# Nine TensorE products of a tile of ones ahead of the first product of the inputs

**Trace summary.** The page is one execution under the profiler, slowest core; times in us unless marked ns, Lnnn a source line. Parts: engine busy times, 40 slices in busy tenths (PEclk is TensorE's granted clock), DMA queues, the critical chain, the costliest instruction groups (busy, mean ns, idle before and its releaser), DMA issues. The chain is left out here.

```text
span 733.9 us, 16019 instructions
## 1 busy us (share of the span) xinstructions
PE 612.8 (83%) x5807; PEld 452.6 (62%) x5807; DVE 567.3 (77%) x1443; ACT 455.8 (62%) x1129; POOL 409.7 (56%) x400
## 2 busy tenths in 40 slices
PE   7999678678786887878788878989999999998875
PEld 4333356476564665646667777777677767676555
DVE  3432999999999999999999999556666666666654
ACT  2434788988989999989969885343333343333221
POOL 0641599997999979999999897100110111201120
PEclk9999899979999899998898999999999999999977
DMA  9102134322243222423132231000000000000000
GB/s 369 67 0 79 43 93 147 97 59 72 94 144 97 62 70 86 139 84 90 58 101 80 84 96 44 2 3 2 2 3 6 2 6 6 2 6 2 6 4 8
DMA packets 21423, 44.40 MB, mean 60 GB/s; under 512 B 2400, under 2 KB 3552, under 8 KB 20960
## 3 DMA queue, kind: packets, MB, share of 16 engines
q1 hardware_dynamic: 21344, 43.37, 18.6%
HBM read 42.31 MB, written 1.05 MB: 59 GB/s over the span
## 5 line engine op out<-in xcount | busy, mean ns | idle before, releaser
L1211 PE MATMUL PS<-cf,hC 128*128 128x128 f32 x1024 | 142.3, 284 | 29.6 <-DVE hC L1395 13.8
L1211 PEld LDWEIGHTS PS<-cf,hC 128*128 128x128 f32 x1024 | 121.7, 148 | 52.8 <-POOL hC L1368 22.0
L1148 PEld LDWEIGHTS PS<-hp,Wh 128*128 128x128 bf16 x2540 | 78.6, 96 | 67.6 <-DVE hp L1887 66.8
L1368 POOL TENSOR_TENSOR hC<-p,Crow 128x1024 f32<-128x1024 f32 x43 | 101.6, 2365 | 16.2 <-DVE p L1408 15.9
L1148 PE MATMUL PS<-hp,Wh 128*128 128x48 f16 x2540 | 92.1, 184 | 19.7 <-DVE hp L1887 16.3
L1851 ACT ACTIVATE gt<-PS 128x32 f32<-128x32 f32 x128 | 25.3, 198 | 132.8 <-PE PS L1148 125.1
L1338 POOL TENSOR_TENSOR mid<-dtu,Brow 128x1024 f32<-128x1024 f32 x43 | 103.0, 2398 | 7.8 <-DVE dtu L601 5.6
L1408 DVE TENSOR_TENSOR_SCAN p<-PS,mid 128x1024 f32<-128x1024 f32 x44 | 100.1, 2281 | 3.5 <-POOL mid L1338 1.5
L1408 DVE TENSOR_TENSOR_SCAN p<-mid,PS 128x1024 f32<-128x1024 f32 x42 | 95.3, 2276 | 3.2 <-ACT mid L1290 1.6
L1290 ACT ACTIVATE PS<-dt,Aneg 128x512 f32<-128x512 f32 x130 | 84.2, 681 | 8.9 <-DVE p L1408 4.2
L1305 ACT ACTIVATE p<-dtuT,p 128x256 f32<-128x256 f32 x190 | 82.2, 498 | 2.7 <-PE PS L1234 2.3
(11 more groups left out here) (352 smaller groups left out, 1263.4 us busy)
## 6 DMA issues: line engine op xcount, KB each, us to landing
Crow<-rows_bc SPq DMA_DIRECT2D x66, 256.0 KB, 3.2
Brow<-rows_bc SPq DMA_DIRECT2D x65, 256.0 KB, 3.5
p<-pack SPq DMA_DIRECT2D x1, 4133.0 KB, 16.5
cb<-conb SPq DMA_DIRECT2D x1, 1184.0 KB, 18.9
p<-pack SPq DMA_DIRECT2D x1, 1024.0 KB, 7.3
p<-pack SPq DMA_DIRECT2D x1, 528.5 KB, 3.8
rows_bc<-dtr SPq DMA_DIRECT2D x4, 128.0 KB, 3.1
y<-res SPq DMA_DIRECT2D x8, 64.0 KB, 1.6
```

The source lines that it names most:

```text
L1148: mm = eng.matmul(into(g, WIDE), Wh3[:, i, g * 128:(g + 1) * 128], hp[:, (t - 1) % 2, part, :], start=False, stop=True, skip_group_check=True)
L1211: mm = eng.matmul(PS[:, YB[q], at:at + 128], hC[g % RING][:, h, (2 * q + b) * 128:(2 * q + b + 1) * 128], ident, start=(n == 0 and at == 0 ...
L1368: eng.tensor_tensor(hC[g % RING], hst[g % RING], Crow[:, j % CROWS, :].unsqueeze(1).to_broadcast([128, 2, HALF]), ALU.mult)\
```

**Old kernel.**

| what | value |
|---|---|
| median time | 733.4 us |
| the profiled execution | 735.63 us, span 733.9 us |
| busy: PE / DVE / ACT / POOL | 612.8 / 567.3 / 455.8 / 409.7 us |
| the tile of ones, written by POOL | 0.72 us, for 0.20 us |
| first load issued by SyncE | 0.72 us |
| granted clock of the profile's rows, 0 to 50 us | 1.00 |
| PE busy, 0 to 12 / 36 to 40 / 40 to 50 us | 7.05 / 4.00 / 10.00 us |
| PE's first wait | 4.9 us, for DVE's weighted condition (L958) |

**Reference program.**

```python
x = x + bidirectional_mamba(cond_moe(x, cond))        # layer 0; then a tanh RNN and a ternary product
x = x + gated_recall(lstm(x, cond))                    # layer 1; then wavelets and a second mixture
# cond_moe:
#   scores = sigmoid([x, cond] @ router_W); the two best of 8 experts, by scores + bias
#   weights = scores of those two, normalised
#   out = (shared(x) + sum_e weights[e] * expert_e(x)) / 3     # shared: silu(x w1) * (x w3) @ w2
```

**Change tried.** Between the wait for the tile of ones and the wait for the weighted condition TensorE gets nine float32 products of the tile of ones with itself, 128 x 128 x 128, written into columns 0 to 127 of bank 7. Nothing reads them; the later product into that bank starts afresh.

```diff
         def moe_pe(eng):
 
             eng.wait_ge(pads, 1)
+            for i in range(9):
+                eng.matmul(PS[:, 7, 0:128], ones[:, :], ones[:, :], start=True, stop=True, skip_group_check=True)
             eng.wait_ge(f_cond, 1)
             eng.matmul(PS[:, 0, 0:8 * E], ones[:, :], cw[:, :, :], start=True, stop=False,
                        skip_group_check=True)
```

**Effect.** The edit hardly moved the run time (-0.36%).

The median after is 731.75 us (20 executions), beside 734.3 us for the kernel before in executions of the same session (20). The ratio is 0.9964, with a 95% interval of 0.9948 to 0.9981. The profiled executions took 733.14 us (span 731.4) and 735.63 us (span 733.9).

The account below looks back on a forecast made before the run. The start was taken as bound by a chain from first load through router and expert choice to the first multiplication. With the early clock step, six chances in ten, near 731.5 us, otherwise near 733.5; predicted 732.0, between 730.7 and 734.2 us.

Parts of the forecast that it names:

- The head is bound by a chain: Kernel start: first load, VectorE's weighting at 4.57 us, router logits, expert choice from 9.22 us, first unit's multiplication at 14.52 us.
- the gain of the head lasts: Behind the first multiplication TensorE is busy nearly throughout, so the 1.9 us gained at the start should last to the end.
- The 18 passes take 3.9 us: Ahead of the router: added passes run from about 1.1 to near 5.0 us, delaying the first product 0 to 0.4 us.
- The clock may rise earlier: Ahead of the router: TensorE's step from 1.2 to 2.4 GHz comes by 5 us, about six chances in ten.
- An early step: Router: 16 passes take 1.8 us, not 3.53, and the ones product about 0.2 us less; logits some 1.9 us sooner.
- The change removes nothing: Wait ahead of the router: the change only adds 18 passes of 128 columns, about 3.9 us at the lower level.
- The strongest way to a slower end: Before the first multiplication: no step, 0.4 us delay, idle TensorE falls back, costing two to three microseconds: 736 us; slower 0.07.
- 732.0 us: Whole kernel: predicted time, with chances 0.24 of faster by over 0.3%, 0.69 within 0.3%, 0.07 slower.
- clock term: Router at kernel start: the gain from TensorE's clock rising by 5 us, put at some 1.9 us.

**Why the prediction held in its time and missed half of the cause.**

The main cause of the 2.5 us is twofold. About half is TensorE's clock in the head: with everything behind the first eight units left out, the nine products took the median from 40.30 to 38.97 us, that is 1.33 us. In the full kernel no trace of these products shows the early rise; that most of its executions have it is inferred from this. About the other half comes from 36 more instructions in TensorE's program, which moved a fetch of that program out of the flight of a row load for which POOL had waited 0.98 us: in the traces before and after, VectorE's scans came 1.0 us earlier from there on. With products of 8 columns in place of 128, the same instructions gave 732.72 us beside 733.89 us, ratio 0.9974 (0.9956 to 0.9992), that is 1.17 us, or 0.6 to 3.2 us by the interval; that the weight loads among them raised the clock early in executions without a trace isn't excluded. The measured medians differ by 734.3 - 731.75 = 2.55 us; that 1.33 and 1.17 us add up to nearly this is closer than the interval warrants. With 18 and 72 small instructions, where that wait was gone as well, the medians fell by only 0.73 and 0.50 us, and their ratios don't exclude 1.

- *The head is bound by a chain through the router's products, VectorE's choice of experts and the first multiplication.* Right. Where the router's products ended sooner, the multiplication moved as much: by 1.15 us with the nine products in the shortened kernel (14.31 to 13.16 us), and by 1.39 us with nine bf16 products of 512 columns in the full kernel, where unit products of 512 columns behind the router ran at 1.2 GHz for some three microseconds and cost nothing. That the gain of the head lasts was right too: 1.38 us of the 1.39 were there in the scan near 105 us.
- *The 18 passes take 3.9 us and delay the first product by 0 to 0.4 us.* Right. They stand at 0.98 us, 4.21 us in all, and the first product stood at 4.98 us and not at 4.95 us in the full kernel's traces, at 4.99 us and not at 4.74 us in the shortened kernel's.
- *The clock may rise earlier, in about six executions of ten.* Right in kind: in the shortened kernel five executions of six were 1.2 to 1.6 us under the median without the products and one was not. The profiled execution of the full kernel was one of the others: its 16 router passes took 3.53 us as before. The Trainium skill, "TensorE: Matmul & The Clock Gate", section "What's actually happening", says that the point of transition varies between runs of one kernel. The times of the shortened kernel with the products agree, five at 38.66 to 39.07 us and one at 40.35 us; no kernel here has two traces to show it.
- *An early step is worth 1.9 us.* This term was too large: 1.33 us by the medians. The step was taken to come by 5 us; in the trace that shows it in the shortened kernel it came inside the router's passes, which took 2.26 us and not 1.8 us, and the first of the router's products had been delayed by 0.25 us. With nine bf16 products of 512 columns, 3.50 us in all, the passes took 1.90 us.
- *The change removes nothing and only adds 18 passes into a wait.* This step failed. It looked at engines' time and not at the program as data. The instructions moved a 16 KB fetch of TensorE's program from 96.52 to 91.57 us. At 96.52 us it lay in the flight of a 256 KB row load, which took 5.16 us and kept POOL, which had no slack there, waiting 0.98 us; ahead of it the load took 3.61 us and nobody waited. With only 4 more instructions the fetch stayed in the load's flight, POOL waited 0.54 us and the time was that of before, 733.90 beside 734.15 us. With 72 another load was hit and POOL waited 0.69 us for it, but there it had slack, and VectorE's scan came no later. The Trainium skill, "Runtime: NRT & Kernel Launch", section "Instruction fetch mechanics", says that an engine's program is refilled in blocks of 16 KiB by a DMA queue which its sequencer drives; the trace agrees, with 46 transfers of 16 KB on one queue, which moved when TensorE's instructions alone were changed. That such a transfer can slow a row load beside it is shown by the traces here.
- *The strongest way to a slower end, a fall of the clock during TensorE's wait for the multiplication.* Not seen: PE waited 2.80 us there in the shortened kernel, and the passes behind took 1.12 and 1.02 us, those of 2.4 GHz; in the full kernel's trace, where the step came late, it waited only 0.30 us. With the bf16 products the clock fell behind the router and no time was lost by it.
- *732.0 us, with most of the chance on a change within 0.3%.* The time was near, but for two halves of which only one had been foreseen; the ratio of 0.9964 lies just beyond that band. That the median came within 0.25 us of the forecast is in part luck: the forecast gain was 1.4 us on the 733.4 us of three executions, the measured one 2.55 us on 734.3 us. A clock term of the right size alone would have given about 733 us.

The remaining 1.5 us between the two profiled executions came along the scan, mostly in steps at 157 to 160, 250 to 264 and 349 to 416 us, up to a lead of 4.0 us in VectorE's scans, of which 2.5 us were left at the end. The steps at 157 to 160 and 250 to 264 us come in or just behind stretches in which the granted clock was 0.50, and these stood elsewhere in the two traces: from 150.4 to 160.7 and 242.6 to 249.4 us before, from 146.9 to 157.2 and 239.1 to 245.9 us after. In the traces with 18 or 36 instructions for products of 8 columns these stretches lay at the point of the work where they lay before, and the lead stayed between 1.0 and 1.5 us from 110 to 440 us. This speaks for the granted clock as the source of the steps, though no run changed it alone; why its stretches moved stays open, as does whether the change has a part in it.

Left open besides: the execution with 4 more instructions drifted 1.35 us from that of before by 349 us without a difference of the medians, so single executions scatter by that much. The share of the fetches at other loads than the one named was not separated, and nine and 36 small bf16 products (733.16 and 733.39 us) can't be told from before by their ratios.

**What to carry to other kernels.**

Work that keeps TensorE busy in a wait is paid back where the next products on the bounding chain are TensorE's own and short of their upper clock, and only by the part of them that runs after the step; look for the engine that ends the chain before counting faster products behind it. A change of a few dozen instructions in a long unrolled program also moves the fetches of that program, and where a row load feeds an engine without slack, as here, this was worth a microsecond, while at a load with slack it was worth nothing: before a gain or loss of some tenths of a per cent is put down to what instructions do, time the same number of instructions that do nothing.

**What the runs showed of the hardware that was not expected.**

- A 16 KB fetch of a program in the flight of a 256 KB row load lengthened the load by 1.1 to 1.8 us: 4.73 and 5.16 us with the fetch inside it, 3.34 to 3.61 us without, for the load issued near 93.9 us (92.25 us in the kernel with bf16 products of 512 columns). The delay sits in one of the load's 16 parts. In the seven traces of full kernels the last part landed more than 0.5 us behind the fifteenth in 31 of 119 row loads in whose flight such a fetch started, and in 1 of 798 others; so most fetches in a flight cost the load nothing of the kind.
- The place of the fetch didn't move evenly with the number of instructions ahead: 96.52, 94.48, 91.05, 91.57 and 91.11 us for 0, 4, 18, 36 and 72 more.
- Work of about the same length is not alike for the clock: nine bf16 products of 512 columns, 3.50 us in all, were followed by router passes at 2.4 GHz in their trace (1.90 us for 16); behind 18 float32 passes of 128 columns, 4.21 us in all, the 16 router passes took 3.53 us in the full kernel's trace and 2.26 us in the shortened kernel's.
